# T v and T k in a TensorE loop beside the inverses, and a delta rule that loads them

### What does this kernel compute?

```python
def _delta_rule_chunkwise(q, k, v, beta):
    q = _l2norm(q); k = _l2norm(k)
    v = v * beta[..., None]
    kb = k * beta[..., None]
    ...
    A = jnp.where(tri_strict, -(kbc @ jnp.swapaxes(kc, -1, -2)), 0.0)
    M = eye - A
    T = solve_triangular(M, jnp.broadcast_to(eye, M.shape), lower=True)
    u = T @ vc
    w = T @ kbc

    def step(S, inp):
        q_i, k_i, u_i, w_i = inp
        attn = jnp.where(causal, q_i @ jnp.swapaxes(k_i, -1, -2), 0.0)
        u_adj = u_i - w_i @ S
        o_i = q_i @ S + attn @ u_adj
        return (S + jnp.swapaxes(k_i, -1, -2) @ u_adj, o_i)
    _, o = jax.lax.scan(step, S0, (mv(qc), mv(kc), mv(u), mv(w)))
    ...
local_s = _fir(v_direct, fir_s)     # causal filters of 3, 15 and 63 taps, one per channel
local_m = _fir(v_direct, fir_m)
local_l = _fir(v_direct, fir_l)
o = probs[..., 0:1] * local_s + probs[..., 1:2] * local_m + probs[..., 2:3] * local_l + probs[..., 3:4] * delta_out + probs[..., 4:5] * v_direct
```

### Which lines change?

`fir_and_inverses` now makes u and -w itself. VectorE does its four groups of inverses first and the FIR sums after them. After each pair of groups ScalarE stores the inverses, the SyncE queue loads T, v and k of the four sequences back in two sets of buffers, TensorE makes u and w, and ScalarE copies them out of PSUM and stores them in two new scratch tensors. The first twelve sequences are prepared ahead of the FIR, the last four between its groups. The buffers are ten sequences' worth of the input rows that stay in SBUF; those rows are loaded again in `delta_rule`. `delta_rule` loads u and w in place of T, v and k, and its first step waits for five transfers for each sequence instead of three; the TensorE parts and ScalarE copies for u and w are gone from it.

```diff
@@ fir_and_inverses
+        UP, WP = ([pb(f"{n}{v}", [P, TPS, D]) for v in range(2)] for n in ("UP", "WP"))
+        lent = [res["x"][:, TPS * n:TPS * (n + 1), :] for n in range(LENT)]
+        tT, vb, kb, uo, wo = (lent[2 * n:2 * n + 2] for n in range(5))
...
+            def prep_loads(s):
+                e, r, k = sequence(s)
+                v = s % 2
+                sp.wait_ge(mats_out[e][r % 2], 16 * (r // 2 + 2))
+                if s >= 2:
+                    sp.wait_ge(w_done, CPT * (s - 1))
+                    sp.wait_ge(u_done, s - 1)
+                for c in range(CPT):
+                    x0 = (s % 2) * 64 + c * 16
+                    sp.dma_start(tTx[v][rows(c), :, :], scr["T"][k // GP, x0:x0 + 16, :].rearrange("x (j i) -> j x i", i=CH)).then_inc(prep_in[v], 16)
+                sp.dma_start(flat(vb[v]), scr["vb"][k]).then_inc(prep_in[v], 16)
+                sp.dma_start(flat(kb[v]), scr["kb"][k]).then_inc(prep_in[v], 16)
...
+            for r in range(3):
+                if r + 2 < SHARE:
+                    matrices(sp, "pool", r + 2)
+                    matrices(sp, "dve", r + 2)
+                for s in range(4 * r, 4 * r + 4):
+                    prep_loads(s)
+            prep_loads(12)
+            prep_loads(13)
+            for n in range(TB, D // GC):
+                if n in (4 * TB, 5 * TB):
+                    prep_loads(14 + n // TB - 4)
+                toeplitz(n)
             sp.wait_ge(fir_summed, D // GC)
             sp.dma_start(scr["ofir"].rearrange("b (j t) d -> (b j) t d", t=WIN), oc[:, :, :]).then_inc(oc_out, 16)
-            matrices(sp, "pool", 3)
-            matrices(sp, "dve", 3)
             sp.wait_ge(oc_out, 16)
...
@@ VectorE
-            solve_group(0)
+            for k in range(SHARE):
+                solve_group(k)
...
-            for k in range(1, SHARE):
-                solve_group(k)
...
@@ ScalarE
+            def prepared(s):
+                _, _, k = sequence(s)
+                v = s % 2
+                act_e.wait_ge(u_done, s + 1)
+                if s >= 2:
+                    act_e.wait_ge(uw_out[v], 32 * (s // 2))
+                act_e.activation(uo[v], UP[v][:, :, :], ACT.Copy).then_inc(u_ready, 1)
+                act_e.wait_ge(w_done, CPT * (s + 1))
+                act_e.activation(wo[v], WP[v][:, :, :], ACT.Copy, scale=-1.0).then_inc(w_ready, 1)
+                act_e.wait_ge(u_ready, 2 + s + 1)
+                act_e.dma_start(scr["u"][k], flat(uo[v])).then_inc(uw_out[v], 16)
+                act_e.wait_ge(w_ready, 2 + s + 1)
+                act_e.dma_start(scr["w"][k], flat(wo[v])).then_inc(uw_out[v], 16)
+            for r in range(3):
+                store_inverse("pool", r)
+                store_inverse("dve", r)
+                for s in range(4 * r, 4 * r + 4):
+                    prepared(s)
+            act_e.wait_ge(win_in, 16 * BATCH)
+            stack(0)
+            stack(1)
+            store_inverse("pool", 3)
+            store_inverse("dve", 3)
+            for n in range(2, D // GC):
+                stack(n)
+                if n in (13, 17, 21, 25):
+                    prepared(12 + (n - 13) // 4)
...
@@ TensorE
+            with pe.Fori(0, 6) as i:
+                prepare(i, 0)
+                prepare(i, 1)
+            with pe.Fori(0, 2) as i:
+                fir(i)
+            with pe.Fori(0, 2) as i:
+                fir(2 * i + 2)
+                prepare(i + 6, 0)
+                fir(2 * i + 3)
+                prepare(i + 6, 1)
+            with pe.Fori(0, 2) as i:
+                fir(i + 6)
@@ delta_rule
                 for b in range(GB):
+                    sp.dma_start(us[m][:, b, :, :], seq("u", b).rearrange("p (t d) -> p t d", d=D)).then_inc(main_in[m], 16)
                     sp.dma_start(flat(kk[m][b][:, :, :]), seq("k", b)).then_inc(main_in[m], 16)
+                    sp.dma_start(wq[m][b][:, :, 0, :], seq("w", b).rearrange("d (n i) -> d n i", i=CH)).then_inc(main_in[m], 16)
                     sp.dma_start(wq[m][b][:, :, 1, :], seq("qT", b).rearrange("d (n i) -> d n i", i=CH)).then_inc(main_in[m], 16)
                     sp.dma_start(flat(aT[m][b][:, :, :]), seq("attnT", b)).then_inc(main_in[m], 16)
+                if g == 1:
+                    sp.dma_start(res["x"][:, 0:TPS * LENT, :], x[0:LENT, :, :].rearrange("b (t p) d -> p (b t) d", p=P)).then_inc(x_again, 16)
+            sp.wait_ge(x_again, 16)
...
-            for b in range(GB):
-                for j in range(TPS):
-                    u_part(0, b, j)
-                    w_part(0, b, j)
...
-                        pe.wait_ge(main_in[g % 2], 16 * 3 * GB * (g // 2 + 1))
-                    if g + 1 < TURNS:
-                        u_part(g + 1, n // TPS, n % TPS)
+                        pe.wait_ge(main_in[g % 2], 16 * 5 * GB * (g // 2 + 1))
...
-                    if g + 1 < TURNS:
-                        w_part(g + 1, n // TPS, n % TPS)
```

More of the change, by code:

```diff
@@ L20 @@
 WIN = 64
+LENT = 10
 NWIN = SEQ // WIN
@@ L488, in fir_and_inverses @@
         F = [pb(f"F{n}", [P, 2, 512]) for n in range(2)]
+        UP, WP = ([pb(f"{n}{v}", [P, TPS, D]) for v in range(2)] for n in ("UP", "WP"))
+        lent = [res["x"][:, TPS * n:TPS * (n + 1), :] for n in range(LENT)]
+        tT, vb, kb, uo, wo = (lent[2 * n:2 * n + 2] for n in range(5))
+        tTx = [ap.rearrange("p t (h i) -> p (t h) i", h=H) for ap in tT]
+        prep_in, uw_out = ([sem(f"{n}{v}") for v in range(2)] for n in ("prep_in", "uw_out"))
+        u_done, w_done, u_ready, w_ready, pe_waits = (sem(n) for n in ("u_done", "w_done", "u_ready", "w_ready", "pe_waits"))
         win_in, own, pown, toep_in = sem("win_in"), sem("own"), sem("pown"), [sem(f"toep_in{n}") for n in range(TB)]
@@ L512, in matrices, with sequence, rows, toeplitz @@
                     eng.dma_start(am[e][k % 2][p0:p0 + 16, :, :], src).then_inc(mats_in[e][k % 2], 16)
+        def sequence(s):
+            r, e = s // 4, ("pool", "dve")[s % 4 // 2]
+            return e, r, (first[e] + r) * GP + s % 2
+        def rows(c):
+            return slice(c * CH, (c + 1) * CH)
         @block.sync
         def _(sp):
+            def toeplitz(n):
+                sp.wait_ge(fir_done, n + 1)
+                rows_ = w["fir_pad"][n * (GC * F3):(n + 1) * (GC * F3), :]
+                src = bass.AP(tensor=rows_.tensor, offset=rows_.offset, ap=[[1, P], [PADW, GC * F3], [1, WIN]])
+                sp.dma_start(toep[n % TB][:, :, :], src).then_inc(toep_in[n % TB], 16)
+            def prep_loads(s):
[10 more added lines that the diff above has]
+                sp.dma_start(flat(kb[v]), scr["kb"][k]).then_inc(prep_in[v], 16)
             matrices(sp, "dve", 0)
+            matrices(sp, "dve", 1)
             for b in range(BATCH):
@@ L519, in _ @@
                                                        ap=[[D, P], [WIN * D, NWIN], [1, D]])).then_inc(win_in, 16)
[L520 to L528, removed]
+            for n in range(TB):
+                toeplitz(n)
[10 more added lines that the diff above has]
+                    prep_loads(14 + n // TB - 4)
+                toeplitz(n)
             sp.wait_ge(fir_summed, D // GC)
             sp.dma_start(scr["ofir"].rearrange("b (j t) d -> (b j) t d", t=WIN), oc[:, :, :]).then_inc(oc_out, 16)
-            matrices(sp, "pool", 3)
-            matrices(sp, "dve", 3)
             sp.wait_ge(oc_out, 16)
@@ L637, in _ @@
             act_e.dma_start(pw[:, :, :], scr["probs"].rearrange("(w t) g -> w t g", t=WIN)).then_inc(pw_in, 16)
-            act_e.wait_ge(win_in, 16 * BATCH)
             vw = vwin[:, :, :, :].rearrange("p b j d -> p (b j) d")
[L640 to L645, removed]
@@ L647, in _, with stack, store_inverse @@
-            for e, k in (("dve", 0), ("pool", 0), ("pool", 1), ("dve", 1), ("pool", 2), ("dve", 2), ("pool", 3), ("dve", 3)):
+            def stack(n):
+                act_e.wait_ge(fir_done, n + TB - 1)
+                act_e.activation(vst[n % 2][:, :, :], vw[:, :, n * GC:(n + 1) * GC].rearrange("p w c -> p c w"), ACT.Copy).then_inc(vst_ready, 1)
+            def store_inverse(e, k):
                 act_e.wait_ge(solved[e], k + 1)
                 act_e.dma_start(scr["T"][first[e] + k], um[e][k % 2][:, :, :].rearrange("p a b -> p (a b)")).then_inc(mats_out[e][k % 2], 16)
+            def prepared(s):
[11 more added lines that the diff above has]
+                act_e.dma_start(scr["w"][k], flat(wo[v])).then_inc(uw_out[v], 16)
@@ L650, in _ @@
+            for v in range(2):
+                act_e.wait_ge(uw_out[v], 32 * (BATCH // 2))
             for e in ("pool", "dve"):
@@ L656, in _, with prepare, fir @@
             pe.sem_inc(fir_done, TB)
-            with pe.Fori(0, D // GC // TB) as i:
+            pe.sem_inc(u_ready, 2)
+            pe.sem_inc(w_ready, 2)
+            def prepare(i, v):
+                wait_apart(pe, prep_in[v], i * (16 * (CPT + 2)) + 16 * (CPT + 2), pe_waits)
+                wait_apart(pe, u_ready, 2 * i + (v + 1), pe_waits)
```

(49 more changed lines are left out.)

### What did one profiled run look like?

The page is one execution under the profiler, slowest core; times in us unless marked ns, Lnnn a source line. Parts: engine busy times, 40 slices in busy tenths (PEclk is TensorE's granted clock), DMA queues, the critical chain, the costliest instruction groups (busy, mean ns, idle before and its releaser), DMA issues. The chain is left out here.

```text
span 1983.6 us, 47506 instructions
## 1 busy us (share of the span) xinstructions
PE 1143.9 (58%) x17255; PEld 923.9 (47%) x17255; DVE 1268.5 (64%) x3085; ACT 667.7 (34%) x1399; POOL 996.7 (50%) x1183
## 2 busy tenths in 40 slices
PE   5777820450015657761323323669999847777785
PEld 4555520440014656651323322569999813444453
DVE  5878739779931222235887887945555558888884
ACT  4545510330001212211112111025555325676676
POOL 5566648508700000003433431668888578888851
PEclk7767655895555555555565565879999968888898
DMA  5242389584148262116020004012222111111100
GB/s 164 85 148 85 138 126 219 106 166 115 37 98 193 62 141 63 41 31 195 22 64 22 21 0 137 1 40 69 71 71 70 53 41 27 35 35 41 32 22 22
DMA packets 284972, 154.10 MB, mean 78 GB/s; under 512 B 171776, under 2 KB 250624, under 8 KB 284656
## 3 DMA queue, kind: packets, MB, share of 16 engines
q1 hardware_dynamic: 246512, 119.15, 23.9%
q0 software_dynamic: 8416, 17.25, 3.3%
q10 hardware_dynamic: 29856, 15.18, 3.2%
HBM read 91.16 MB, written 60.36 MB: 76 GB/s over the span
## 5 line engine op out<-in xcount | busy, mean ns | idle before, releaser
L975 POOL MEMSET ao_mhalf<- 128x16 f32 x1 | 0.1, 117 | 319.4 <-POOLq L672 319.4
L1345 DVE TENSOR_TENSOR ex_hid<-ex_hp,ex_b 128x512 f32<-128x512 f32 x135 | 93.4, 692 | 97.3 <-PE ex_hp L1395 96.3
L1494 POOL DMA_INDIRECT tl_yk<-scratch_ys,slots x128 | 134.1, 1047 | 36.1 <-issue 35.2
L1322 POOL DMA_INDIRECT ex_xin<-scratch_c,row_of x135 | 131.8, 976 | 33.4 <-issue 32.7
L1395 PE MATMUL ex_hp<-ex_xT,ex_w1s 128*128 128x128 f32 x1080 | 145.2, 278 | 4.7 <-POOL ex_w1s L1329 4.3
L1404 PE MATMUL ex_yp<-ex_w,ex_hT 128*128 x1080 | 144.6, 277 | 1.3 <-ACT ex_hT L1372 1.3
L1395 PEld LDWEIGHTS ex_hp<-ex_xT,ex_w1s 128*128 128x128 f32 x1080 | 133.8, 195 | 5.3 <-issue 5.3
L1404 PEld LDWEIGHTS ex_yp<-ex_w,ex_hT 128*128 128x128 f32 x1080 | 132.0, 193 | 2.7 <-issue 2.0
L757 PE MATMUL dr_UP<-dr_vb,dr_tT 32*32 32x32 f32 x2048 | 46.0, 239 | 147.9 <-DMA dr_kb<-scratch_kb 136.0
L1372 ACT ACTIVATE ex_hT<-ex_hid 128x512 f32<-128x512 f32 x135 | 85.2, 631 | 133.0 <-DVE ex_hid L1345 127.2
L664 PE MATMUL fi_F<-fi_toep,fi_vst 128*128 128x192 f32 x256 | 51.2, 347 | 126.6 <-DVEq L607 95.1
(11 more groups left out here) (322 smaller groups left out, 3588.8 us busy)
## 6 DMA issues: line engine op xcount, KB each, us to landing
fi_toep<-in_fir_pad SPq DMA_DIRECT2D x32, 384.0 KB, 3.6
scratch_ys<-ex_ys SPq DMA_DIRECT2D x135, 64.0 KB
fi_vwin<-scratch_v SPq DMA_DIRECT2D x16, 512.0 KB, 11.3
scratch_v<-di_vt SPq DMA_DIRECT2D x16, 256.0 KB, 2.2
scratch_vb<-di_vb SPq DMA_DIRECT2D x16, 256.0 KB, 2.1
scratch_k<-di_kt SPq DMA_DIRECT2D x16, 256.0 KB, 2.4
scratch_kb<-di_kb SPq DMA_DIRECT2D x16, 256.0 KB, 2.8
scratch_qT<-di_kq SPq DMA_DIRECT2D x16, 256.0 KB, 3.2
```

The source lines that it names most:

```text
L1322: pool.indirect_dma_start(out=xin[j % DEEP][:, :], out_offset=None, in_=tokens, in_offset=bass.IndirectOffsetOnAxis(ap=res["row_of"][:, j: ...
L1345: dve.tensor_tensor(hid[i % 2][:, :, :], h_ps[i % 2][:, :, :], by_channel, ALU.add).then_inc(hid_ready, 1)
L1494: pool.indirect_dma_start(out=yk[b % 2][:, n, t, :], out_offset=None, in_=scr["ys"], in_offset=bass.IndirectOffsetOnAxis(ap=res["slots"][: ...
```

### How fast was the old version?

| | before |
|---|---|
| median of three runs | 1984.57 us (1984.06 to 1992.81) |
| the profiled execution | 1985.32 us |
| its span in the trace | 1983.6 us |
| VectorE busy | 1268.5 us (64%) |
| TensorE busy | 1143.9 us (58%) |
| GpSimd busy | 996.7 us (50%) |
| ScalarE busy | 667.7 us (34%) |
| `fir_and_inverses` | about 272 to 572 us |
| `delta_rule` | about 572 to 884 us |

### What happened to the run time?

Run time went down by 3.4%.

The kernel after takes 1919.08 us (median of four runs, 1918.76 to 1921.61), against 1986.13 us for the kernel before (four runs, 1984.06 to 1992.81). The ratio is 0.966, with a 95% interval of 0.9634 to 0.9685. The profiled execution took 1921.61 us, with a span of 1919.9 us, 63.7 us less than before.

What follows compares the result with a forecast made beforehand. Each of the two changed stages was taken as bound by its own chain, with TensorE in the delta rule's. From 1984.6 us, 95 gained there and 30 lost in the stage before gave about 1920 us, between 1902 and 1946.

Steps and rivals of the forecast that it cites:

- the delta rule: `delta_rule`: without the u and w work between its serial steps it gives back about 95 us.
- the stage before it: Inverses and FIR, reordered with VectorE's work unchanged: ends at about 602 instead of 572 us, 30 us lost.
- Every turn near 46 us: Delta rule, turns one to three: each comes near the last turn's 46.5 us, giving 28.7, 34.1 and 23.4, together 86 us.
- The stretch ahead of the first step: Delta rule's start, 39.65 us: only 5.2 MB of loads remain, about 31 us with the landing, a gain of 8 us.
- The inverses back to back: Stage before the delta rule: VectorE's groups run in succession from 311 us, GpSimd ends near 471, the fourth group near 483.
- The FIR and the store: After the inverses: FIR of 93 us plus four preparations at 2 us ends at 584; the exposed 12.4 us store follows.
- The way to the other side: Preparations of u and w: serial chains of about 20 us, stage ending near 690, kernel about 2007 us; slower given 0.03.

### Why was the prediction right, and where its terms were not?

**The total.** Forecast were 1920 us, between 1902 and 1946; measured were 1919.08 us. Two terms were too large and cancelled in part: the delta rule was to give 95 us and gave 86.3 (311.9 to 225.6 us), and the stage before it was to lose 30 us and lost 24.0 (its successor begins at 595.98 instead of 571.95 us). The difference, 62.2 us, is within 1.5 us of what the span shows (63.7); where that remainder arose was not looked for. The medians differ by 67 us; the kernel before scatters by 8.8 us between its runs. That the forecast came within 1 us is luck; that it came within its range is not, since each term had the right sign and the misses were small beside the gain: 15 us too much in turns one to three, 6 us too little ahead of the first step and 6 us too much lost in the stage before.

**The main cause of the gain.** The prediction said that without the products of u and w between the steps each turn of the delta rule would come near the last one, because TensorE stands in the chain of steps. The direction held, but what those products cost was not mainly their run time. It was that they raised the number of TensorE's instructions 1.7 times (from 1472 to about 2500 products in a full turn, and as many weight loads), and TensorE waited about once for every 16 KB packet of them. In turns one to three these waits, which the profile calls issue because they end with nothing that it shows, were 74.8 us before and 16.3 us after, 58.5 of the 71.1 us gained there. TensorE's busy time fell by 44.0 us in these turns, but 28.9 us of that came back as waits for VectorE. Two runs show it from the other side. With 32 calls of small products a step put back alone, without a transfer, the kernel took 2000.07 us and the turns were 75 to 79 us long again. With two calls of large products a step in their place, which kept TensorE busy longer (53 to 54 us of a turn instead of 49 to 50), the kernel took 1935.33 us and the turns were 54 to 56 us long. That it is not the kind of product is seen in the new preparation: its loop of six passes ran the same 32x32 products, and TensorE waited three times in the first pass, while the instruction queue q8 moved four packets, and not once in the five later passes, while it moved none. That the wait is for the instructions themselves is inferred from these counts and from the 58 waits and 58 packets in the three turns before, not seen directly. Nor is a packet always waited for: with the large products 35 packets went with 4 waits.

**Every turn near 46 us.** The prediction took the whole length of turns one to three above the last turn's 46.5 us as gain. This was the largest miss: 86 us were forecast for turns one to three, and 71.1 were measured. The turns stopped at 51.8, 52.4 and 50.6 us. The prediction checked that a turn's 5.2 MB would arrive in time, and they did; it did not see that transfers lengthen the waits of TensorE even when nobody waits for their data. With the later turns' transfers left out of the kernel after, the turns took 44.9, 46.1 and 45.4 us, and the waits called issue fell from 16.3 to 0.5 us. In the kernel before, leaving them out shortened the three turns by 16 us in all and left them at 66 to 73 us, so the transfers of T, v and k were a second cause there and not the first.

**The stretch ahead of the first step.** A gain of 8 us was forecast and 14.4 us came (39.7 to 25.3 us). The 5.2 MB moved at 207 GB/s and not at the 188 GB/s that the row of before gave, and the first step began on their arrival.

**The inverses back to back.** This held: the fourth group of VectorE was to end near 483 us and ended at 484.5. It took 41.75 us with GpSimd at work beside it until 477.0 us (471 was forecast), where the last group, alone, took 28.65 us before. The Trainium skill, "SBUF — State Buffer", section "SBUF: two separate sides", says that an instruction of VectorE with two SBUF inputs and one of GpSimd that reads SBUF exclude each other on a shared pair of ports; both products and sums of an inverse read two SBUF operands, and the two lengths agree with that. No run here isolates the ports.

**The FIR and the store.** The FIR was to end at 584 us and ended at 581.6, with its weights 97.1 us long against 92.5 before. The prediction allowed 8 us for the four preparations between its groups; 4.6 us came, and what share of them is the preparations' is not shown, as the granted clock of the stretch was 0.90 against 0.94 before. The store of the sums, 4 MB, which the inverses used to cover, now stands alone at the end, as forecast, but took less: from the end of the sums to the next stage 14.4 us passed, where 18 were forecast.

**The way to the other side.** The strongest way to a slower kernel was that each preparation is a serial chain of storing, loading, multiplying and storing again of about 20 us, and that the twelve follow one another. The length was about right: the first ran from the store of VectorE's inverses at 354.6 us to the store of w at 374.2. But with two sets of buffers they overlapped. The three rounds of four sequences took 41.0, 32.6 and 19.1 us, where 30 to 40 were estimated, and the twelfth was stored at 461.9 us, 22.6 us before the inverses ended.

### What carries over to other kernels?

Where TensorE runs many very short products in straight-line code, count its instructions and not only its busy time. Idle time that ends with nothing that the profile shows (called issue), at a fixed distance and at any product alike, points to the stream of instructions as the limit. Moving such products out of the code that others wait for, and into a loop, can then pay more than their run time: putting them back lengthened three turns by 77.7 us, with 42.4 us more of busy time. Where a large transfer is put beside such code, look whether it lengthens those waits, as it did here even though its data came early. Work that was hidden behind a later step, as the store of the sums was, comes to light when that step is moved ahead of it, so follow what the moved work used to cover.

### What did the runs show of the hardware?

- Before the change TensorE stood still about once for each packet of instructions, after it less often: 20 waits and 20 packets of 16 KB (0.33 MB) in turn two before, 7 waits and 12 packets in the same turn after. The Trainium skill, "Runtime: NRT & Kernel Launch", section "Instruction fetch mechanics", says that an engine's instructions are refilled in blocks of 16 KiB, 256 instructions. The trace agrees: with the small products put back, 2502 products and 2501 weight loads went with 20 packets in turn two, 250 a packet.
- The same section of the Trainium skill says that the cost of crossing a block is "mostly hidden". With steps of about 3 us and 10 to 12 packets a turn it was, as long as the later turns' transfers were left out (0.5 us of waits in three turns; 16.3 us with them). With 19 or 20 packets a turn it was not: 57.1 us in three turns of the kernel before without the later turns' transfers, 74.8 us with them.
- The preparation of u and w runs as a TensorE loop. Between 354.6 and 484.5 us it ran 3072 products and as many weight loads, and the instruction queues moved 4 packets (q8) and 3 (q14) in that time; TensorE's waits called issue were 3, of 7.6 us in all. These 4 packets and 3 waits all fell in the first of its six passes. In straight-line code, at 250 instructions a packet, it would be about 25 packets (an estimate from these counts).
- Data in motion did not hold TensorE up where no instruction packet moved on q8: in the five later passes of the loop, at 196 GB/s, it had no wait called issue in 2560 products. In the turns of the delta rule the same waits grew with the transfers (0.5 us without and 16.3 us with them in the kernel after).
